# Attention and expert kernel on 8 cores: tile 2's attention products moved ahead of tile 1's experts, a transpose with the permutation as its matrix, x laid out with two tokens a partition, the bias spread by a DMA

### What does this kernel compute?

```python
x = x + attention(layernorm(x))        # (4, 1024, 256) float32
x = x + ffn(layernorm(x))

# attention: of each token over its own 16 heads, head size 16
qkv = (x @ W_qkv).reshape(b, s, 3, 16, 16)
scores = einsum('bshd,bsHd->bshH', q, k) / sqrt(16)
out = einsum('bshH,bsHd->bshd', softmax(scores), v).reshape(b, s, 256) @ W_out + b_out

# ffn: 16 experts of 176 rows, 4 groups, the best 2 groups, the best 4 experts,
# weights = sigmoid scores, normalised; all experts are computed and weighted
g = silu(x @ W1_e) * (x @ W3_e) * combine
y = sum_e g @ W2_e
z = silu(x @ Ws1.T) * (x @ Ws3.T) @ Ws2.T
return y + z
```

### Which lines change?

- x is read with tokens 2p and 2p+1 of each 256 in partition p, in two DMAs of 256 KB (before: 128, 128 and 256 KB); the output is written in the same layout.
- The bias comes by one DMA that writes the row to all 128 partitions, issued after the fourth attention matrix. Before, one row of 1 KB came in, TensorE spread it by a product with ones (`bias_spread`), and ScalarE copied it out (`bias_out`).
- `att_transposed` uses TensorE's transpose, with the permutation matrix in the place of the identity, where it was an ordinary product.
- The transpose of tile 2's norm goes to another bank (`pa`), so that it needs not wait for tile 1's `n2_lo`; `comb_spread(0)` waits for its copy in turn.
- Tile 2's q, k and v products, its dots and what the other engines do for it stand ahead of, or between, tile 1's last steps; one warm-up product (`filler`) is left out.
- New orders in all engine lists. Among them, GpSimd adds the bias to tile 0 before it computes the inverse deviations (`rstd`) of tiles 0 and 1, and ScalarE copies both q and k of tile 0 before tile 1's transposed norm.

```diff
--- before.py
+++ after.py
-        n1t_at = [ops[:, t % 2 * D:t % 2 * D + D] for t in range(TILES)]
+        n1t_at = [ops[:, :D], ops[:, D:], pa[:, :D], ops[:, D:]]
...
-        x_v, out_v = x.rearrange("(t p) d -> t p d", p=P), out.rearrange("(t p) d -> t p d", p=P)
+        x_v = x.rearrange("(n p t) d -> n p (t d)", p=P, t=2)
+        out_v = out.rearrange("(n p t) d -> n p t d", p=P, t=2)
...
-            sp.dma_start(xs[0], x_v[0]).then_inc(x_in[0], 16)
-            sp.dma_start(xs[1], x_v[1]).then_inc(x_in[1], 16)
+            sp.dma_start(xs_all[:, :2 * D], x_v[0]).then_inc(x_in[0], 16)
             load(0)
             load(1)
             load(2)
-            sp.dma_start(bias_row, b_out[None, :]).then_inc(bias_in, 16)
-            for n in range(3, 7):
+            load(3)
+            sp.dma_start(bias[:], b_out[None, :].broadcast_to([P, D])).then_inc(bias_in, 16)
+            for n in range(4, 7):
                 load(n)
-            sp.dma_start(xs_all[:, 2 * D:].rearrange("p (t d) -> p t d", d=D),
-                         x_v[2:].rearrange("t p d -> p t d")).then_inc(x_in[2], 16)
+            sp.dma_start(xs_all[:, 2 * D:], x_v[1]).then_inc(x_in[1], 16)
             for n in range(7, PIECES + 4):
                 load(n)
             sp.wait_ge(y_done, 1)
-            sp.dma_start(out_v[:2].rearrange("t p d -> p t d"), xs_all[:, :2 * D].rearrange("p (t d) -> p t d", d=D)).then_inc(y_out, 16)
+            sp.dma_start(out_v[0], xs_all[:, :2 * D].rearrange("p (t d) -> p t d", d=D)).then_inc(y_out, 16)
             sp.wait_ge(y_done, 2)
-            sp.dma_start(out_v[2], xs[2]).then_inc(y_out, 16)
+            sp.dma_start(out_v[1, :, 0], xs[2]).then_inc(y_out, 16)
...
             exp_next()
             n1_out(0)
             qk_out(0, 0)
+            qk_out(0, 1)
             n1_out(1)
-            qk_out(0, 1)
             values_out(0)
-            bias_out()
+            qk_out(1, 0)
             split_piece(0)
+            split_piece(1)
             values_out(1)
-            qk_out(1, 0)
+            qk_out(1, 1)
             values_grouped(0)
             softmax_exp(0, 0)
-            qk_out(1, 1)
             softmax_exp(0, 1)
-            split_piece(1)
             split_piece(2)
             split_piece(3)
             split_piece(4)
             at_out(0)
...
+            n1_out(2)
             values_grouped(1)
             split_piece(5)
+            softmax_exp(1, 0)
             x1_out(0)
-            softmax_exp(1, 0)
             split_piece(6)
             softmax_exp(1, 1)
             n2_hi(0)
             split_piece(7)
+            qk_out(2, 0)
+            router_exp(0)
+            at_out(1)
+            qk_out(2, 1)
...
                 if t == 0:
-                    pool.wait_ge(bias_done, 1)
+                    pool.wait_ge(bias_in, 16)
 
                 pool.wait_ge(n_out[0], t + 1)
                 tt(xs[t], xs[t], bias[:], ALU.add).then_inc(xb_done, 1)
...
-            nc.gpsimd.memset(ones, 1.0).then_inc(consts, 1)
             nc.gpsimd.memset(qkv[:, :2, :, HD + GROUP:], 0.0).then_inc(consts, 1)
             nc.gpsimd.memset(qkv[:, 2, :, HD:HD + 1], 1.0).then_inc(consts, 1)
             nc.gpsimd.memset(qkv[:, 2, :, HD + 1:], 0.0).then_inc(consts, 1)
             nc.gpsimd.memset(vg[:], 0.0).then_inc(consts, 1)
 
+            add_bias(0)
             inverse_deviation(0, 0)
             inverse_deviation(0, 1)
             split_piece(0)
             split_piece(1)
-            add_bias(0)
+            inverse_deviation(0, 2)
             split_piece(2)
+            inverse_deviation(1, 0)
             split_piece(3)
-            inverse_deviation(1, 0)
             add_bias(1)
             split_piece(4)
             split_piece(5)
             inverse_deviation(1, 1)
+            add_bias(2)
             split_piece(6)
-            inverse_deviation(0, 2)
-            add_bias(2)
             split_piece(7)
             split_piece(8)
+            inverse_deviation(0, 3)
             split_piece(9)
             split_piece(10)
             split_piece(11)
-            scaled(2)
             split_piece(12)
             split_piece(13)
             split_piece(14)
             split_piece(15)
+            scaled(2)
...
                 if norm == 0:
-                    dve.wait_ge(x_in[min(t, 2)], 16)
+                    dve.wait_ge(x_in[t // 2], 16)
...
             centred(0)
             statistics(0, 1)
             moments(0, 1)
+            centred(1)
             variance(0, 0)
             variance(0, 1)
-            centred(1)
             qk_transposed(0, 0)
             qk_transposed(0, 1)
             v_transposed(0)
+            qk_transposed(1, 0)
             maximum(0)
             shift(0, 0)
+            shift(0, 1)
             v_transposed(1)
-            shift(0, 1)
-            qk_transposed(1, 0)
             qk_transposed(1, 1)
+            statistics(0, 2)
             divided(0, 0)
             divided(0, 1)
+            moments(0, 2)
             divided(0, 2)
-            statistics(0, 2)
+            centred(2)
+            variance(0, 2)
             maximum(1)
             shift(1, 0)
             statistics(1, 0)
             moments(1, 0)
             shift(1, 1)
             variance(1, 0)
+            statistics(0, 3)
...
-                if t % 2:
+                if t == 1:
                     pe.wait_ge(n1_sb, t)
-                if t >= 2:
+                if t == 3:
                     pe.wait_ge(n2_lo_done, 2)
                 transposes(n1t_at[t], xn[t % 2]).then_inc(n_ps[0], 1)
...
-            def bias_spread():
-
-                pe.wait_ge(consts, 4)
-                pe.wait_ge(bias_in, 16)
-                mm(hb[0][:, D:], ones, bias_row, start=True, stop=True).then_inc(bias_ps, 1)
-
             def filler(n):
 
-                mm(pa[:, n % 2 * D:n % 2 * D + D], ident[:], ident[:, None, :].broadcast_to([P, 2, P]), start=True, stop=True)
+                to = hb[0][:, D:] if n == 2 else pa[:, n * D:n * D + D]
+                mm(to, ident[:], ident[:, None, :].broadcast_to([P, 2, P]), start=True, stop=True)
...
                 if t == 0:
                     wait_load(pe, s)
-                if t == 1 and s == 0:
-                    pe.wait_ge(bias_done, 1)
                 plain(qkv_ps[t][s], nt[t % 2], s).then_inc(qk_ps, 1)
...
                 for k in range(KD):
-                    last = mm(at_t[:, k * P:(k + 1) * P], att[:, k * P:(k + 1) * P], perm[:], start=True, stop=True)
+                    last = nc.tensor.transpose(at_t[:, k * P:(k + 1) * P], att[:, k * P:(k + 1) * P], perm[:])
                 last.then_inc(at_ps, 1)
...
                 pe.wait_ge(comb_done, t + 1)
+                if t == 0:
+                    pe.wait_ge(n1_sb, 3)
...
-            for n in range(4):
+            for n in (0, 1, 2, 0):
                 filler(n)
             n1_transposed(0)
-            filler(0)
-            n1_transposed(1)
+            filler(1)
             qk(0, 0)
             qk(0, 1)
-            filler(1)
+            n1_transposed(1)
             values(0)
-            bias_spread()
+            qk(1, 0)
             dots(0)
+            qk(1, 1)
             values(1)
-            qk(1, 0)
             v_grouped(0)
             scores_turned(0, 0)
-            qk(1, 1)
             scores_turned(0, 1)
             attended(0, 0)
             attended(0, 1)
             dots(1)
             att_transposed(0)
             v_grouped(1)
+            n1_transposed(2)
             projection(0)
             scores_turned(1, 0)
+            qk(2, 0)
             scores_turned(1, 1)
             attended(1, 0)
             n2_transposed(0)
             attended(1, 1)
+            qk(2, 1)
             up(0, 0)
-            up(0, 1)
             att_transposed(1)
             projection(1)
+            up(0, 1)
+            values(2)
+            n2_transposed(1)
             g_transposed(0)
+            up(1, 0)
+            n1_transposed(3)
+            dots(2)
+            comb_spread(0)
             down(0)
-            n2_transposed(1)
-            comb_spread(0)
-            up(1, 0)
+            v_grouped(2)
             up(1, 1)
-            n1_transposed(2)
             up(2, 0)
-            qk(2, 0)
+            qk(3, 0)
             g_transposed(1)
-            qk(2, 1)
+            qk(3, 1)
+            attended(2, 0)
             down(1)
-            values(2)
             up(2, 1)
             comb_spread(1)
...
             n2_transposed(3)
+            up(14, 0)
             comb_spread(2)
-            up(14, 0)
             up(14, 1)
             down(13)
+            up(15, 0)
             g_transposed(14)
-            up(15, 0)
+            down(14)
+            comb_spread(3)
             up(15, 1)
-            comb_spread(3)
-            down(14)
...
```

More of the change, by code:

```diff
@@ L282, in values_out @@
                 if t == 0:
-                    act.wait_ge(consts, 7)
+                    act.wait_ge(consts, 6)
```

(244 more changed lines are left out.)

16 lines of the change are left out of this document (2 added, 14 removed).

### Where does the old version spend its time?

One profiled execution on the slowest core, in us unless ns is written; L12 is line 12 of the kernel. 1 busy time (PEld: TensorE's weight loads), 2 busy tenths in 40 slices (PEclk: granted clock), 3 DMA queues, 4 the chain that ended last, 5 costly groups with the idle time before them and its releaser, 6 DMA issues.

```text
span 161.4 us, 3623 instructions; the slowest of 8 cores (160.5 to 161.4 us)
## 1 busy us (share of the span) xinstructions
PE 151.7 (94%) x1426; PEld 140.9 (87%) x1426; DVE 87.2 (54%) x220; ACT 81.9 (51%) x152; POOL 84.1 (52%) x82
## 2 busy tenths in 40 slices
PE   6899979689999999999999999889999999999993
PEld 5568768579989999998998999779999999999992
DVE  6378985854977543673961454966233515313342
ACT  3154967875947992594389236172322303222420
POOL 5204499099389996877994955100422233333330
PEclk9999999999999999999999999999999999999999
DMA  6899999999700000000000000001000000000001
GB/s 85 208 304 309 297 265 295 268 281 276 240 3 4 0 0 6 0 0 4 0 0 4 2 0 4 0 27 40 4 0 0 0 4 0 0 0 4 0 0 65
DMA packets 6898, 12.10 MB, mean 75 GB/s; under 512 B 737, under 2 KB 1762, under 8 KB 6882
## 3 DMA queue, kind: packets, MB, share of 16 engines
q1 hardware_dynamic: 6738, 11.75, 25.6%
q10 hardware_dynamic: 144, 0.13, 0.2%
HBM read 11.36 MB, written 0.52 MB: 74 GB/s over the span
## 4 chain that ended last, share of the span: by engine, by line
PE 83%; DVE 5%; ACT 4%; DMA 4%; issue 2%; SPq 1%; DVEq 0%
PE hb L1193 38%; PE scores L1238 10%; PE y L1238 8%; PE scores L1036 5%; DMA w_att<-weights 4%; PE hb L1020 4%; PE ops L1132 2%; PE ops L1036 2%; PE scores L1101 2%; PE hb L1036 2%; PE y L1221 1%; PE scores L1221 1%; PE ops L1142 1%; PE ops L1045 1%; PE pa L1193 1%
## 5 line engine op out<-in xcount | busy, mean ns | idle before, releaser
L1193 PE MATMUL hb<-xt,w_hi 128*128 128x256 f32 x336 | 55.2, 286 | 0.0
L515 POOL TENSOR_TENSOR w_lo<-loaded,w_hi 128x512 fp32r<-128x512 f32 (+3 forms) x36 | 47.1, 1328 | 10.1 <-ACT w_hi L259 10.1
L533 POOL TENSOR_TENSOR g<-g,spread 128x512 f32<-128x512 f32 x21 | 27.1, 1289 | 47.6 <-ACT g L353 33.3
L1193 PEld LDWEIGHTS hb<-xt,w_hi 128*128 128x128 f32 x336 | 45.9, 189 | 0.5
L1193 PE MATMUL hb<-xt,w_lo 128*128 128x256 f32 x168 | 33.5, 280 | 0.0
L806 DVE TENSOR_TENSOR g_lo<-hb,g_hi 128x512 fp32r<-128x512 f32 (+1 forms) x25 | 16.7, 670 | 25.5 <-ACT g_hi L364 25.4
L353 ACT ACTIVATE g<-hb 128x512 f32<-128x512 f32 (+1 forms) x25 | 14.4, 576 | 25.8 <-PE hb L1193 16.9
L364 ACT ACTIVATE g_hi<-hb 128x512 fp32r<-128x512 f32 (+1 forms) x25 | 14.5, 579 | 24.6 <-PE scores L1238 10.5
L1193 PEld LDWEIGHTS hb<-xt,w_lo 128*128 128x128 f32 x168 | 25.8, 189 | 0.0
L800 DVE TENSOR_TENSOR hb<-hb,g 128x512 f32<-128x512 f32 x21 | 14.7, 698 | 19.9 <-POOL g L533 14.1
L259 ACT ACTIVATE w_hi<-loaded 128x512 fp32r<-128x512 f32 (+3 forms) x36 | 21.6, 642 | 0.0
(11 more groups left out here) (159 smaller groups left out, 246.2 us busy)
## 6 DMA issues: line engine op xcount, KB each, us to landing
loaded<-weights SPq DMA_DIRECT2D x33, 256.0 KB, 5.8
w_att<-weights SPq DMA_DIRECT2D x4, 256.0 KB, 6.0
loaded<-weights SPq DMA_DIRECT2D x1, 384.0 KB, 7.1
loaded<-weights SPq DMA_DIRECT2D x1, 368.0 KB, 7.0
loaded<-weights SPq DMA_DIRECT2D x1, 352.0 KB, 7.7
xs<-x SPq DMA_DIRECT2D x2, 128.0 KB, 2.9
xs<-x SPq DMA_DIRECT2D x1, 256.0 KB, 7.9
out<-xs SPq DMA_DIRECT2D x1, 256.0 KB, 2.2
```

Of the source, the lines that this page charges most:

```text
L515: tt(w_lo[:, piece_cols(k)], loaded[k][:], w_hi[:, piece_cols(k)].bitcast(F32), ALU.subtract).then_inc(piece_lo_p, 1)
L533: tt(gates_of(k)[0], gates_of(k)[0], spread[UNITS[k][1]][:].rearrange("p q t -> p (q t)"), ALU.mult).then_inc(scaled_done, 1)
L1193: last = mm(bank[:, q * PT:(q + 1) * PT], w[:, first:first + P], xt[p][:, part, k2, :], start=w is w_hi and part == 0 and k2 == 0, stop=w ...
```

### How fast was the old version?

| what | us |
|---|---|
| median of 3 runs | 163.31 (163.29 to 163.57) |
| the profiled execution, its own time | 163.23 |
| its span, first to last instruction, slowest core | 161.4 (cores 160.5 to 161.4) |
| TensorE busy (PE) | 151.7, 94% |
| VectorE (DVE) | 87.2, 54% |
| ScalarE (ACT) | 81.9, 51% |
| GpSimd (POOL) | 84.1, 52% |
| share of TensorE on the chain that ended last | 83% |

### What was expected?

TensorE was taken to bound the kernel, busy for 151.7 of 161.4 us. Savings of 3.6 us and a delay of 1.7 us gave 163.3 - 3.6 + 1.7 = 161.4 us, range 159.0 to 164.0.

### Faster or slower?

Run time went up by 2.6%.

The changed kernel takes 167.55 us (median of 4 runs, 167.36 to 169.01), against 163.30 us before on the same chip: 1.0256 times the time before, 95% interval 1.0234 to 1.0277, so 4.25 us slower. The ratio and its interval leave out slow executions, here the one of 169.01 us, in which one die ran longer at a lower clock. The prediction was 161.4 us.

A forecast was written before the change was run, and what follows sets the result against it.

The forecast's parts named there:

- this addition and its wait for the bias: GpSimd adds tile 0's bias ahead of the first two inverse deviations: these come some 4.5 us later, 1.7 us on the end.
- tile 2's products in the gaps: TensorE, 20 to 36 us: 2.8 us of tile 2's work moved into 2.7 us free; 2.2 us taken as saved.
- The savings: Whole kernel: 2.2 us from gaps, 0.9 from the transpose, 0.5 from bias spreading, one filler and new order; together 3.6 us.
- The transpose: Permuting product on TensorE: 0.45 us each, a transpose of the same size 0.22; four times 0.23 saves 0.9 us.
- the price of the delay: Start of the kernel: bias at about 9.3 us, dots some 2 us later, 1.7 us of this on the end.
- The landing: Bias DMA, issued just behind the fourth matrix: about 6.0 us needed to land, so the bias is there at about 9.3 us.
- The dots: Tile 0's dots, behind the late deviations: they should come some 2 us later, as they waited for other things too.
- The share that reaches the end: Of the dots' delay of some 2 us, 1.7 us was put on the end; tile 1's product before them recovers little.
- Its way to a slower kernel: Attention of tiles 0 and 1 moves 3 us, only a third of the gaps filled: 164.3 us; slower given 0.18.

### Why was the prediction wrong?

**The main cause.** The change costs 4.25 us because GpSimd adds the bias to tile 0 before it computes the inverse deviations of tiles 0 and 1, and so waits at 3 us for a DMA that lands at 9.2 to 12.1 us, and TensorE, idle behind it, loses half its clock for a time on most cores (five of eight in the profiled execution). With that one addition moved back behind the deviations the changed kernel took 159.63 us, 3.9 us less than before (0.9745 times, 0.9692 to 0.9798). All the rest of the change together saves time.

**What was right: the place and the sign of the terms that it had.** The prediction named this addition and its wait for the bias as what the change adds, and tile 2's products in the gaps as the main gain. The savings were forecast at 3.6 us, and 3.9 us were measured once the late bias was out of the way. TensorE was busy for 14.96 us between 20 and 36 us in place of 13.27, so 1.7 us of the gaps in that stretch were filled (forecast: 2.2). But over the whole span of the slowest core TensorE's idle time fell by 0.4 us only (9.7 to 9.3), its busy time by 3.0 (151.7 to 148.7), where the forecast had most of the gain as idle time. The ends of matmuls are modelled in the profile, so this split is rough; still, that the savings came out near the forecast is in part luck. The transpose was put at 0.9 us; alone it measured 0.5, with an interval (0.9945 to 1.0004) that holds no change as well. With the old orders, the three local parts of the change (x with two tokens a partition, the bias by its new DMA but added late, the transpose) saved 0.8 us; the new orders saved the other 3.2. Which of their many moves give it was not taken apart.

**The step that failed first: the price of the delay.** The prediction had the bias there at 9.3 us, tile 0's dots some 2 us late, and put 1.7 us on the end. Three things were mis-sized.
- The landing. It was read from the median of four loads of weights, 6.0 us from issue. The DMA that writes one row to 128 partitions took 7.7 us on the slowest core, and its landing differed from core to core: the addition that waits for it began at 9.22, 9.36, 10.31, 10.67, 10.81, 10.96, 11.66 and 12.05 us on the eight. Two cores are as forecast, but the time is that of the slowest core, so the late ones count.
- The dots. On the core where the bias came at 9.2 us they began at 12.99 us, 2.4 us later than on that core before (10.59). Where it came at 10.7 us they began at 14.44 us, 3.3 us later (11.16 before). With TensorE kept busy through the wait the latest began at 15.61 us, where the latest before began at 11.27.
- The share that reaches the end. From the dots on nothing absorbed it. The cores at full clock took 146.7 to 147.0 us from the start of their dots to the end, whether these began at 10.05 to 11.13 us (the addition moved back), at 12.99 to 14.44 (the changed kernel) or at 14.77 to 15.61 (warm-up products in the wait). With the delay left in and TensorE kept busy through the wait, the kernel took 164.26 us: 4.6 us above the 159.6 without the delay, where 1.7 were forecast.

**The step that was missing: the clock.** The prediction took TensorE's times for fixed. In the wait it stood idle from 8.3 to 12.6 us on the slowest core; its granted clock fell to 0.5 of full, 1.2 GHz, and came back at 22 us; in the 9.4 us from 12.6 us on it got through 80 matmul records where a core equally late but at full clock had 146. That core spanned 165.6 us, the other 161.2. Ten warm-up products put into the wait held the clock at 0.997 or more on all cores and took the time from 4.25 us above the kernel before to 0.65: 3.6 us for the clock alone, known to about 1 us. The Trainium skill, "TensorE: Matmul & The Clock Gate", section "Part 1: The HAM clock gate", says that "the default state is throttled, and activity releases the throttle"; the trace agrees: the five cores that lost the clock had waited 3.7 to 5.5 us in this place, the three that kept it 2.2 to 3.6 us. The length of the wait alone does not decide it, though: with the bias issued early, six cores lost the clock after waits of 2.2 to 3.2 us.

**The mend that failed.** It was expected that issuing the bias ahead of the matrices would take the loss away, with the addition left ahead of the deviations. It did not. Issued right behind x, the bias still landed 6.9 us after its issue on the slowest core, and the attention matrices behind it took 8.6 us in place of 5.4: 164.26 us again. Whether the addition would be harmless there with a bias that comes in time stays open.

**The sum, as it came out.** -0.8 for the local parts, -3.2 for the orders, +4.6 for the delay, +3.6 for the clock: +4.2 us. The prediction had -3.6 and +1.7. Its way to a slower kernel had the delay at 3.0 us and savings of 2.0, and ended at 164.3: 3 us too low. The missing clock (3.6) and the delay (1.6 more) outweigh the savings (2.0 more).

### What carries over to other kernels?

An engine's list is a queue: before putting a step that waits for a DMA ahead of steps that others wait for, ask what stands behind it, and price the wait by the latest landing of all cores. A bound engine that is left idle near the start pays twice, once for the wait and once for the clock after it; if the wait can't be avoided, harmless products ahead of the instruction that waits (not behind it) saved the second part here. When a large bundle of changes ends slower, look at the fastest cores of it: here two were at 159.7 and 159.9 us, below every core before (160.5 or more), which suggests at once that the rest of the change saves time. And a gap that is filled in one stretch counts only if it doesn't open again in another: compare the idle time over the whole span, too.

### What did the runs show of the hardware?

- One row of 1 KB written by a DMA to 128 partitions (128 KB) is slow here: 6.9 us from issue to landing on the slowest core with only 256 KB of x ahead of it (6.5 to 6.9 us on seven cores, 4.4 on one). Behind the four matrices it took 6.1 to 8.9 us on the eight cores of the changed kernel and 6.8 to 10.3 us with the old orders, when the 256 KB matrices took 5.4 and 5.6 us on the slowest cores of those two. While it and the matrices behind it were under way, between 4 and 7 us, that slowest core's DMA moved 100 GB/s at a busy share of 0.75 (188 GB/s at 0.84 in the same stretch of the changed kernel), and 239 GB/s in the 2 us after. Whether the single source row, its small pieces or the eight cores reading at once makes it slow was not tried.
- The Trainium skill, "DMA: Bandwidth & Descriptors", section "Why a DMA increments its semaphore by 16 and not by 1", has each of a DMA's engines report for itself, after its own data, and only all 16 together mean that it has landed. No run here shows the single engines; the runs show only when all 16 had reported, which is what the addition waits for.
- The clock's fall differed between cores with nearly the same wait: in the changed kernel those that waited 3.58 and 3.66 us ended with mean clocks of 0.999 and 0.979. With the bias issued early, a core that waited 2.24 us fell to half its clock (0.52 between 12 and 14 us, mean 0.986), and one that waited 2.55 us did not (1.000).
- On the slowest core of the changed kernel the half clock lasted from about 11.8 to 22 us, although TensorE was busy for 9.33 of the last 9.4 us of it.
